# Attention passes of a graph network: block numbers read earlier, additions that signal by themselves, lag 7 for four heads

### What does this kernel compute?

```python
# second layer (8 heads of 16)
att = ((q[dst] + qp) * k[src]).sum(-1) * inv_sqrt_dk
m = jax.ops.segment_max(att, dst, num_segments=N)
e = jnp.exp(att - m[dst])
s = jax.ops.segment_sum(e, dst, num_segments=N)
w = e / s[dst]
h = jax.ops.segment_sum(w[..., None] * val, dst, num_segments=N)
...
# fourth layer, per head (4 heads, then 1), z = lrelu(fc(h))
a = a_src[src] + a_dst[dst]
e = lrelu(a * ev)
ne = e * m_w[0, 0]
m = jax.ops.segment_max(ne, dst, num_segments=n)
ex = jnp.exp(ne - m[dst])
s = jax.ops.segment_sum(ex, dst, num_segments=n)
alpha = ex / denom[dst]
return jax.ops.segment_sum(alpha[:, None] * z[src], dst, num_segments=n)
```

### What was edited?

VectorE reads its block numbers ahead. In a pass with `pair`, two of a step's four are read between the score's first operation and the wait for it, and two behind the one-hot of the step; in `l3a` all four are read behind the one-hot of the step before. TensorE reads the numbers for `look` at the top of the step, ahead of `add_up`. The addition itself raises `added`, which counts every addition. The factor `fs` is computed behind the exponentials of the next step, and the transpose `back` waits for `m_ready`. In `l3a` the lag is 7, the ring 11, and the rescaling of a chunk's first block comes behind the additions of its step.

```diff
-LAG = 6
-HR = 11
+            LAG = 6 if weigh_dve else 7
+            HR = LAG + 5
...
+                        def blocks_ahead(n, first, stop):
+                            if 0 <= n < QT:
+                                places.setdefault(n, []).extend(nc.values_load_multi_w_load_instructions(
+                                    blk_i[0:1, n * G + first:n * G + stop], engines=(mybir.EngineType.DVE,),
+                                    min_val=0, max_val=NB - 1)[1])
+
                         def add_sums(n):
-                            ks = block_numbers(dve, mybir.EngineType.DVE, blk_i, n * G)
+                            ks = places.pop(n)
...
-                                link(dve.tensor_tensor(av, av, slot(n, u), ALU.add))
-                                if u % 2 == 1 or not pair:
-                                    dve.sem_inc(added, 1)
+                                dve.tensor_tensor(av, av, slot(n, u), ALU.add).then_inc(added, 1)
+                                dve.wait_ge(added, n * G + u + 1)
+
+                        def first_block(a):
+                            places["first"] = nc.values_load_multi_w_load_instructions(
+                                blk_i[0:1, a * CH:a * CH + 1], engines=(mybir.EngineType.DVE,), min_val=0,
+                                max_val=NB - 1)[1][0]
+
+                        def rescale_first(a):
+                            dve.wait_ge(f_ready, a + 1)
+                            rescale(dve, link, acc[:, bass.ds(places.pop("first") * ws, ws)], fs)
...
-                            if not pair:
-                                before_sums()
-                                if sums:
-                                    add_sums(n - LAG - 1)
+                            if not pair and sums:
+                                add_sums(n - LAG - 1)
+                            if not pair and chain and k == 3:
+                                rescale_first(a)
...
-                                score["quad"](dve, link, n, rows_of(n), ps_q[:, n % 2, :], exps(n), extra, scored)
+                                score["quad"](dve, link, n, rows_of(n), ps_q[:, n % 2, :], exps(n), extra, scored,
+                                              lambda: blocks_ahead(n - LAG - 1, 0, 2) if pair else None)
...
                                 one_hot(n + 3)
-                            if pair:
-                                before_sums()
-                                if sums:
-                                    add_sums(n - LAG - 1)
+                            blocks_ahead(n - LAG - 1 if pair else n - LAG, 2 if pair else 0, G)
+                            if chain and k == (3 if pair else 2):
+                                first_block(a)
+                            if pair and chain and k == 3:
+                                rescale_first(a)
+                            if pair and sums:
+                                add_sums(n - LAG - 1)
...
                         for n in steps:
...
+                            if 0 <= n + 1 < QT:
+                                ks = block_numbers(pe, mybir.EngineType.PE, blk_i, (n + 1) * G)
                             if 0 <= n - LAG - 1 < QT:
                                 add_up(n - LAG - 1)
...
-                                look(n + 1)
+                                look(n + 1, ks)
...
                             if chain and k == 1:
-                                pe.wait_ge(f_ready, a + 1)
+                                pe.wait_ge(m_ready, a + 1)
...
                                 act.activation(sv, sv, ACT.Exp, scale=scale).then_inc(e_ready, 1)
+                                act.activation(fs[:], ps_f, ACT.Exp, scale=scale).then_inc(f_ready, 1)
...
-                            if 0 <= a < NCH and k == 1:
-                                act.wait_ge(m_ready, a + 1)
-                                act.activation(fs[:], ps_f, ACT.Exp, scale=scale).then_inc(f_ready, 1)
...
-            attend("l3a", H3, 1.0, t_z, Z3, 10, a_dst, H3, gat_score(H3, H3 * D),
+            attend("l3a", H3, 1.0, t_z, Z3, 11, a_dst, H3, gat_score(H3, H3 * D),
```

More of the change, by code:

```diff
@@ L802, in _ @@
                         link = c.link
+                        places = {}
+                        def blocks_ahead(n, first, stop):
[3 more added lines that the diff above has]
+                                    min_val=0, max_val=NB - 1)[1])
                         def add_sums(n):
-                            ks = block_numbers(dve, mybir.EngineType.DVE, blk_i, n * G)
+                            ks = places.pop(n)
                             for u in range(G):
@@ L881, in _ @@
                                 dve.wait_ge(spread, n + 1)
-                                score["quad"](dve, link, n, rows_of(n), ps_q[:, n % 2, :], exps(n), extra, scored)
+                                score["quad"](dve, link, n, rows_of(n), ps_q[:, n % 2, :], exps(n), extra, scored,
+                                              lambda: blocks_ahead(n - LAG - 1, 0, 2) if pair else None)
+                            elif pair:
+                                blocks_ahead(n - LAG - 1, 0, 2)
                             if 0 <= n < QT and k == 3:
@@ L910, in _, with look @@
                     def _(pe):
-                        def look(n):
-                            ks = block_numbers(pe, mybir.EngineType.PE, blk_i, n * G)
+                        def look(n, ks):
                             pe.wait_ge(copied, n + 1)
@@ L935, in add_up @@
                                     if u % 2 == 0:
-                                        wait(pe, added, 2 * n + u // 2 - 3)
+                                        wait(pe, added, n * G + u - 6)
                                     ins = pe.matmul(slot(n, u), lhsT=hot[:, n % HR, u, :], rhs=src[:, 0:ws],
@@ L973, in _ @@
                                 pe.wait_ge(settled, n // 4 + 1)
-                                wait(pe, below_max, n // 4)
+                                wait(pe, f_ready, n // 4)
                                 pe.transpose(ps_s[0:R, :], S[:, n // 4 % 2, :, :].rearrange("p h c -> p (h c)"), ident[:])\
@@ L1435, in score_scratch, with score_quad @@
                 return {"prod": SB(s_, "l1_prod", [P, G, D]), "tmp": SB(s_, "l1_tmp", [P, H1, CH])}
-            def score_quad(dve, link, n, rows, ps_q, out_, s, scored):
+            def score_quad(dve, link, n, rows, ps_q, out_, s, scored, meanwhile):
                 dve.tensor_tensor(s["prod"][:], rows[:, :, 0:D], ps_q.rearrange("p (g d) -> p g d", g=G), ALU.mult)\
                     .then_inc(scored, 1)
+                meanwhile()
                 dve.wait_ge(scored, n + 1)
@@ L1714, in gat_score, with quad @@
         def gat_score(heads, at_):
-            def quad(dve, link, n, rows, ps_q, out_, s, scored):
+            def quad(dve, link, n, rows, ps_q, out_, s, scored, meanwhile):
                 dve.tensor_tensor(out_.rearrange("p h g -> p g h"), rows[:, :, at_:at_ + heads],
                                   ps_q[:, 0:G * heads].rearrange("p (g h) -> p g h", g=G), ALU.add).then_inc(scored, 1)
+                meanwhile()
                 dve.wait_ge(scored, n + 1)
```

### What does the profiler show before the change?

How to read it: one execution, slowest core, us unless ns; L and a number is a source line. 1 busy time by engine, 2 the same in 40 slices (tenths; PEclk the granted TensorE clock), 3 DMA queues, 4 the chain that set the end, 5 groups by cost and what they waited for, 6 DMA issues and landing times. The chain is left out here.

```text
span 5236.8 us, 66054 instructions
## 1 busy us (share of the span) xinstructions
PE 2962.4 (57%) x12448; PEld 2215.0 (42%) x12448; DVE 2739.0 (52%) x7162; ACT 1057.9 (20%) x2798; POOL 2561.5 (49%) x2802
## 2 busy tenths in 40 slices
PE   1000004343366666628999962477777755888865
PEld 0000003333235555525666631355555534777743
DVE  7700034444547777745666647455555554666633
ACT  0000000000000100003334320256656631111101
POOL 0677735777326555405666610444444403777600
PEclk9999985555556766657777756688888876555555
DMA  6521002111223333342222210544444401222300
GB/s 142 22 23 16 14 13 70 51 51 51 26 69 103 92 91 88 84 9 59 53 53 55 53 8 6 170 124 125 124 120 125 125 13 32 52 53 50 49 4 12
DMA packets 345320, 324.61 MB, mean 62 GB/s; under 512 B 213274, under 2 KB 271941, under 8 KB 344965
## 3 DMA queue, kind: packets, MB, share of 16 engines
q0 software_dynamic: 105696, 257.41, 19.7%
q1 hardware_dynamic: 209445, 63.76, 7.1%
q10 hardware_dynamic: 29952, 0.87, 0.3%
HBM read 282.97 MB, written 38.83 MB: 61 GB/s over the span
## 5 line engine op out<-in xcount | busy, mean ns | idle before, releaser
L785 POOL DMA_INDIRECT l3a_gat<-t_z,src_i x416 | 415.0, 998 | 562.1 <-PE l3a_ps_a L944 358.6
L785 POOL DMA_INDIRECT l1a_gat<-t_k,src_i x416 | 399.8, 961 | 335.8 <-DVE l1a_made L1451 177.3
L944 PE MATMUL l3a_ps_a<-l3a_gat,l3a_hot 128*128 128x258 f32 x1664 | 502.4, 454 | 59.8 <-ACT l3a_gat L1776 39.3
L706 POOL DMA_INDIRECT l2e_gat<-t_h,l2e_idx x416 | 413.4, 994 | 220.1 <-PE l2e_ps L1147 109.0
L785 POOL DMA_INDIRECT l3b_gat<-t_zo,src_i x416 | 422.5, 1016 | 191.4 <-issue 122.5
L1776 ACT ACTIVATE l3a_gat<-l3a_gat,l3a_s 128x128 f32<-128x128 f32 x1664 | 497.2, 391 | 0.0
L811 DVE TENSOR_TENSOR l_acc<-l_acc,l3a_ps_a 128x516 f32 x416 | 287.8, 692 | 375.4 <-PE l3a_ps_a L944 366.9
L215 POOL DMA_INDIRECT rec_s<-scat_s_out,scat_s_idx x390 | 401.6, 1030 | 133.6 <-issue 109.8
L706 POOL DMA_INDIRECT l0e_gat<-t_hr,l0e_idx x416 | 397.4, 955 | 112.6 <-issue 73.2
L944 PEld LDWEIGHTS l3a_ps_a<-l3a_gat,l3a_hot 128*128 128x128 f32 x1664 | 355.5, 227 | 180.2 <-ACT l3a_gat L1776 90.4
L1147 PE MATMUL l0e_ps<-l0e_gat,l0e_hot 128*128 128x128 f32 x832 | 213.6, 438 | 349.6 <-DMA l0e_gat<-t_hr,l0e_idx 342.1
(11 more groups left out here) (468 smaller groups left out, 6394.3 us busy)
## 6 DMA issues: line engine op xcount, KB each, us to landing
rec_s<-fill_st SPq DMA_DIRECT2D x26, 288.0 KB
l2f_rec<-rec_s SPq DMA_DIRECT2D x104, 72.0 KB
l0e_gat<-t_hr,l0e_idx POOLq DMA_INDIRECT x416
l1a_plan<-t_plan SPq DMA_DIRECT2D x208, 32.0 KB
l1a_gat<-t_k,src_i POOLq DMA_INDIRECT x416, 2.8
l2e_gat<-t_h,l2e_idx POOLq DMA_INDIRECT x416
l3a_gat<-t_z,src_i POOLq DMA_INDIRECT x416, 3.7
l3b_gat<-t_zo,src_i POOLq DMA_INDIRECT x416, 2.6
```

Of the source, the lines that this page charges most:

```text
L706: pool.indirect_dma_start(out=gat[:, q, u, :], out_offset=None, in_=table, in_offset=bass.IndirectOffsetOnAxis(ap=idx[:, q, u:u + 1], axis ...
L785: pool.indirect_dma_start(out=gat[:, n % ring, u, :], out_offset=None, in_=table, in_offset=bass.IndirectOffsetOnAxis(ap=src_i[:, n * G + ...
L944: ins = pe.matmul(ps_a[:, u % 2 * 2 + h, 0:ws // 2], lhsT=hot[:, n % HR, u, :], rhs=src[:, h * ws // 2:(h + 1) * ws // 2], start=True, sto ...
```

### How long did it take before?

| | |
|---|---|
| median of 3 runs | 5233.7 us (5233.35 to 5243.9) |
| profiled execution, its span | 5238.56 us, 5236.8 us |
| TensorE matmul busy | 2962.4 us (57%) |
| VectorE busy | 2739.0 us (52%) |
| GpSimd busy | 2561.5 us (49%) |
| ScalarE busy | 1057.9 us (20%) |
| mean granted TensorE clock | 0.705 |

### What was predicted before the run?

Passes last about their gathers' busy plus idle time, with VectorE the bound in l1a; 70 (l1a) + 45 (l3b) - 15 (l3a) = 100 us faster, 5134 us, 8 times in 10 between 5055 and 5222.

### What happened to the run time?

Change in run time: +1.6%.

The changed kernel takes 5324.06 us (5320.02 to 5330.51, 4 runs) against 5236.76 us before (median of 4 runs, one more than in the table above): a ratio of 1.0162, 95% interval 1.0149 to 1.0174. It is 87 us slower. The profiled execution took 5326.12 us, its span 5323.9 us, with a mean granted clock of 0.701.

A forecast was written before the change was run, and what follows sets the result against it.

The forecast's parts named there:

- strongest way to the other side: All l3a's moved reads and rescaling on its chain, 105 us lost; l1a and l3b gain at most 90 us: 5249 us.
- the price of this read in `l3a`: In l3a, add_up behind back starts some 1.2 us later, with 5.4 us of matmuls behind it; part of 55 to 60 us.
- 42 us of gain: In l3a, TensorE's reads ahead of look, 1.6 us in the step with the sweep, go: 42 us over 26 chunks.
- 55 to 60 us of loss: In l3a, later add_up behind back, VectorE's reads ahead of joining rows, and rescaling ahead of the score: 55 to 60 us.
- 15 us lost: Net for l3a: TensorE's reads gone from ahead of look, against later starts and rescaling: 15 us slower.
- nothing that the longer lag itself removes: In l3a, the longer lag was seen to remove nothing by itself; no size was given.
- 70 us: In l1a, VectorE's hidden reads and dropped signals save 2.7 us per chunk, over 26 chunks: 70 us faster.
- the forecast of 45 us: In l3b, the same reads go, but gathers' busy time and issue gaps leave less than 191 us of idle: 45 us faster.

### Why was the prediction wrong?

The forecast was 100 us faster (5134 us, at most 5222); the kernel became 87 us slower. **The main cause is one part of the change: TensorE reads its block numbers at the top of the step, behind waits for VectorE.** Moved alone into the kernel before, that read took it from 5242.63 us, its time on that chip, to 5333.64 us (ratio 1.0173); put back alone in the changed kernel, it brought that kernel to 5224.75 us (ratio 0.9974 against the kernel before). Of the 187 us between forecast and result, 109 lie in the four-head pass `l3a`, 50 in the one-head pass `l3b`, 17 in the eight-head pass `l1a` and 11 outside the three. The forecast's own strongest way to the other side had 105 us lost in `l3a`, near the 124 measured, but still 90 us gained in the two other passes together, where 48 were.

**The step that failed is the price of this read in `l3a`.** The forecast saw the mechanism: the reads ahead of `look` (which spreads node rows to edges) go, but `add_up` (which adds the weighted rows), which started straight behind the transpose `back`, starts some 1.2 us later. It set 42 us of gain against 55 to 60 us of loss, the latter for this, VectorE's reads and the rescaling together, and came to 15 us lost. Measured, `l3a` went from 887 to 1012 us.

- The gain was larger than forecast: TensorE's idle time ahead of `look` fell from 79 to 4 us, or 75 us.
- The loss was far larger. With the read moved alone, idle time ahead of `add_up` grew by 95 us, and `add_up` itself was busy 60 us longer for the same matmuls, 503 ns a matmul instead of 454. The pass grew by 86 us net, so this read alone lost some 160 us where 55 to 60 were set for it and two others.
- The forecast looked at one place in a chunk, `back`. There are two: the step behind settling (VectorE's last work on a chunk's scores) also begins with a wait for VectorE. In one chunk of the kernel before, `add_up` began 0.14 us after the start of the transpose there, and its first two tiles were added up while ScalarE still weighed the others. In the changed kernel it began 1.66 us after, 1.36 of them idle.
- The clock was left out of this term. In that `add_up` the granted clock was 1.00 (2.4 GHz) before and 0.58 (mostly 1.2 GHz) after a pause of 2.1 us for settling and 1.36 us for the reads, and 16 matmuls took 6.59 us; before, the first 8 took 1.95 us. Over the pass the granted clock fell from 0.86 to 0.79, and to 0.82 with the read moved alone. The Trainium skill says of this ("TensorE: Matmul & The Clock Gate", "What's actually happening") that "the default state is throttled, and activity releases the throttle"; in this `add_up` the trace agrees, with 0.58 behind the pause and 1.00 without it. The price need not stand right behind the pause: with the read moved alone, one `add_up` behind 1.18 us for settling and 1.36 us for the reads ran at 1.00, and the next one at 0.54. That the pauses lowered the clock is read from such places; no run changed one without the other.

**The rest of `l3a`'s loss, 45 us with TensorE's reads put back, is the rescaling with its lag and VectorE's reads, as the forecast named them; but they do not add up one by one.** On top of TensorE's reads put back, with the lag of 6, its ring and the rescaling ahead of the additions again, `l3a` took 891 us; with VectorE's four reads directly ahead of the additions again, 888 us. Each alone is nearly enough, and the whole kernel then took 5181 and 5183 us, 1.3% faster than before (5250 us on the same chip). Moving only the rescaling behind the one-hot gave 28 us in the changed kernel, and nothing (937 instead of 932 us) once TensorE's reads were back, since it then held up the next additions.

The forecast saw nothing that the longer lag itself removes, and no run showed a gain from it, though none changed the lag alone. It overlooked what the lag costs behind the pass: from the last score of `l3a` to the first of `l3b` the three kernels with lag 6 took 193 to 194 us, the five with lag 7 took 200 to 203.

**In the eight-head pass `l1a` the forecast was right in kind.** It said 70 us; the pass went from 705 to 652 us, 53 us. VectorE's idle time ahead of its additions fell from 152 to 77 us. Part of that is not the reads but the signals dropped between additions, as each now raises its counter itself: the idle time put down to the addition before fell from 26 to 2 us. The part that came back, 26 us, stands ahead of the rescaling, where three reads no longer fit under the one-hot. By estimate, three reads of 0.41 us less the 0.69 us of the one-hot leave 0.55 us there; 1.20 us were measured in one step, and the rest is not explained.

**In the one-head pass `l3b` the forecast of 45 us was wrong.** It took for granted that the same reads go, two of them under the score. That holds in `l1a`, whose score operation takes 0.68 us (680 ns). In `l3b` it takes 150 ns. So the reads stick out behind it: 67 us of VectorE's idle time went ahead of the additions, and 76 us came back ahead of settling (23), the sweep, which is the running maximum over a chunk (14), the one-hot (13) and the rescaling (27). The pass went from 580 to 585 us. TensorE's reads are 16 us of this: with them put back it took 569. That VectorE's reads hold the rest is read from the trace; no run put them back in `l1a` or `l3b`.

### What carries over to other kernels?

A read that blocks an in-order engine is hidden only if work already issued to that engine, or a wait that ends later, covers it at every place where it runs; list the waits that can stand directly ahead of it, in each phase of the loop, before moving it up. Ask how long the operation is that is meant to cover it: 0.68 us covered two reads, 0.15 us did not. And where TensorE sets the pace, a pause can count twice, once as time and once as the clock of matmuls that follow: the read moved alone made the matmuls of `add_up` 60 us longer in a pass of 887 us.

### What did the runs show of the hardware?

- Block numbers read one after another cost some 0.4 us each on VectorE (four in 1.65 us) and nearly the same on TensorE (1.36 to 1.61 us for four). They have no line of their own in the profile: they show as issue, or under the name of whatever semaphore the next instruction also waited for.
- A read does run beside the engine's own earlier work. In `l1a` two reads under a 0.68 us score left VectorE 9.8 us of idle ahead of the 103 reductions that follow, against 3.6 before. The Trainium skill's "Perfetto Trace Analysis", "Sequencer Loop", describes this: engine instructions are pushed into a queue, while the sequencer starts executing control instructions in its microcode. The trace agrees with that. Its other side is shown by the runs alone: a read behind a wait had nothing to hide under, and 1.36 and 1.51 us of it stood ahead of `add_up`.
- The same waits can leave TensorE at either level. In one chunk with TensorE's reads put back, the window of the `add_up` behind settling had a granted clock of 0.76; with VectorE's reads undone as well it was 1.00, although the wait ahead of it was alike (1.27 and 1.23 us). What the engine did earlier in the chunk differed; which part of that decides was not settled.
